# Router logits in PSUM banks of their own, taking turns with transposes, energies and attend passes

## The diff under test

The logits of batches 0 and 1 go to the bank `ps_a[0]`, of batch 2 to `ps_e[2]`, of batch 3 they stay in `ps_r`; projections, attend passes and transposed probabilities swap banks for it. On TensorE each `logits` call stands between other work: after a projection, after an energy matmul, between the products of an attend pass. The third attend pass of a step waits for the router's exponential, which has to read the logits from its bank. On ScalarE `shift_rows(b, 0)` stands ahead of `router_exp`; on VectorE `residual(b, 0)` stands ahead of `compare` and `choose`, the one-hots and the table of batch b-2 move from the end of a step into the next one (except in the last full step), and in the last step the norm stands ahead of `select`. `store_weights` stands later on GpSimd. Cut to its core:

```diff
         ps_r = bank("ps_r", [P, 512])
-        ps_qk = [[ps_a[1], ps_a[0]] if b == 1 else [ps_e[2], ps_e[0]] for b in range(NB)]
+        ps_qk = [[ps_a[1], ps_e[0]] if b == 1 else [ps_e[2], ps_e[0]] for b in range(NB)]
         ps_energy = [ps_e[2], ps_e[0], ps_e[1], ps_e[2]]
-        ps_av = [ps_a[1], ps_a[0], ps_e[0], ps_e[1]]
+        ps_av = [ps_a[1], ps_e[0], ps_a[0], ps_e[1]]
         ps_av_last = [ps_a[1], ps_e[0], ps_e[1], ps_a[0]]
         ps_pT = [[ps_t[0][:], ps_t[1][:]] + [i[:].rearrange("p (t m) -> p t m", t=T) for i in two]
-                 for two in [(ps_e[0], ps_e[1])] + [(ps_a[0], ps_e[2])] * (NB - 1)]
+                 for two in [(ps_a[0], ps_e[1])] + [(ps_e[0], ps_e[2])] * (NB - 1)]
         ps_gt = ps_e[2][:, 0:F].rearrange("p (k m) -> p k m", k=KF)
-        ps_logit = ps_r[:, 0:T * E].rearrange("p (t e) -> p t e", e=E)
+        ps_logit = [bank[:, 0:T * E].rearrange("p (t e) -> p t e", e=E) for bank in (ps_a[0], ps_a[0], ps_e[2], ps_r)]
         ps_cum = ps_r[:, 64:64 + T * E].rearrange("p (t e) -> p t e", e=E)
...
                 top(b + 1, 0)
+                top(b + 1, 1)
                 if b > 1:
-                    route_weights(b - 2)
-                top(b + 1, 1)
+                    row_hots()
+                    col_hots(b - 2)
                 inverse(b + 1, 0)
                 top(b + 1, 2)
-                if b > 1:
-                    add_table(b - 2)
                 inverse(b + 1, 1)
...
                 top(b + 1, 3)
+                if b > 1:
+                    route_weights(b - 2)
+                    add_table(b - 2)
                 norm1(b, 1)
...
                     norm1(b + 1, 0)
+                residual(b, 0)
                 compare(b - 1)
                 choose(b - 1)
-                residual(b, 0)
                 residual(b, 1)
...
                 residual(b, 3)
-                row_hots()
-                col_hots(b - 1)
                 if b < NB - 2:
                     norm2(b, 1)
+                else:
+                    row_hots()
+                    col_hots(b - 1)
...
                 candidates(0)
+                norm2(b - 1, 1)
+                select(0)
                 residual(b, 0, True)
-                select(0)
-                norm2(b - 1, 1)
                 take_blocks(0)
...
                 act.wait_ge(logits_done, T * (b + 1))
-                nc.scalar.activation(ez[:], ps_logit, ACT.Exp, scale=-1.0).then_inc(ez_ready, 1)
+                nc.scalar.activation(ez[:], ps_logit[b], ACT.Exp, scale=-1.0).then_inc(ez_ready, 1)
...
                 evacuate_xnT(b - 1, 1, 1)
-                exponentials(b + 1, 0)
                 normalise(b - 1, 2)
                 normalise(b - 1, 3)
+                exponentials(b + 1, 0)
+                evacuate_xnT(b - 1, 2, 0)
                 exponentials(b + 1, 1)
+                evacuate_xnT(b - 1, 3, 1)
                 exponentials(b + 1, 2)
-                evacuate_xnT(b - 1, 2, 0)
-                evacuate_xnT(b - 1, 3, 1)
                 exponentials(b + 1, 3)
+                shift_rows(b, 0)
                 router_exp(b - 1)
-                shift_rows(b, 0)
                 shift_rows(b, 1)
...
             def step(b):
-                if b > 1:
-                    store_weights(b - 2)
                 scales2(b - 1, 1)
...
                 normalise_probs(b + 1, 3)
+                if b > 1:
+                    store_weights(b - 2)
                 scales2(b, 0)
...
                 for k in range(KN):
-                    mm = nc.tensor.matmul(ps_logit[:, t, :], xnT[:, t % 2, k, :], wg_sb[:, k, :],
+                    mm = nc.tensor.matmul(ps_logit[b][:, t, :], xnT[:, t % 2, k, :], wg_sb[:, k, :],
                                           start=(k == 0), stop=(k == KN - 1))
...
-            def attend(b, t, last=False, under=None):
+            def attend(b, t, last=False, between=None):
...
                     pe.wait_ge(x2_ready, T * (b - 1) + min(t + 2, T))
-                elif t >= 2:
-                    pe.wait_ge(exp_done, T * (b + 1) + t)
+                elif t == 2 and b > 0:
+                    pe.wait_ge(ez_ready, b)
+                elif t > 0:
+                    pe.wait_ge(exp_done, T * (b + 1) + max(t, 2))
                 p_hi, p_lo = probsT_hi[b % 2], probsT_lo[b % 2]
...
                                               start=(n == 0 and k == 0), stop=(n == 2 and k == KN - 1))
-                    if n == 1 and under:
-                        under(0)
+                    if between and n < 2:
+                        between(n)
                 mm.then_inc(av_done, 1)
...
                 transpose_xn(b - 1, 0, 0)
+                project(b + 1, 1)
                 pe.wait_ge(x2_ready, T * (b - 1) + 3)
-                project(b + 1, 1)
+                logits(b - 1, 0)
                 transpose_xn(b - 1, 1, 1)
-                for i in range(3):
-                    energies(b + 1, i)
+                energies(b + 1, 0)
+                logits(b - 1, 1)
+                energies(b + 1, 1)
+                energies(b + 1, 2)
+                transpose_xn(b - 1, 2, 0)
+                energies(b + 1, 3)
+                transpose_xn(b - 1, 3, 1)
                 if b > 1:
                     fill_table(b - 2)
-                energies(b + 1, 3)
-                pe.wait_ge(table_ready, b)
-                for t in range(2):
-                    logits(b - 1, t)
-                for t in range(2, T):
-                    transpose_xn(b - 1, t, t - 2)
-                for t in range(2, T):
-                    logits(b - 1, t)
-                attend(b, 1)
+                logits(b - 1, 2)
+
+                def last_logits(n):
+                    if n == 0:
+                        logits(b - 1, 3)
+
+                attend(b, 1, between=last_logits)
                 attend(b, 2)
                 transpose_probs(b + 1)
+                pe.wait_ge(table_ready, b)
                 ranks(b - 1)
...
             def last_step(b):
+
+                def listing(n):
+                    logits(b - 1, n)
+                    if n == 0:
+                        rank_candidates(0)
+                    else:
+                        list_blocks(0)
...
                 fill_table(b - 2)
-                attend(b, 2, True, rank_candidates)
-                list_blocks(0)
-                attend(b, 3, True)
+                attend(b, 2, True, listing)
+                attend(b, 3, True, lambda n: transpose_xn(b - 1, n + 2, n))
+
+                logits(b - 1, 2)
                 pe.wait_ge(slots_ready, 1)
-                for t in range(2):
-                    logits(b - 1, t)
-                for t in range(2, T):
-                    transpose_xn(b - 1, t, t - 2)
-
                 expert = expert_of(0)
...
                     pe.wait_ge(w13_loaded[k], 16)
-                logits(b - 1, 2)
                 turn(0, 0)
...
             project(1, 0)
+            pe.wait_ge(exp_done, 2)
             project(1, 1)
```

## The computation

```python
q = einsum(ctx, Wq) + bq; k = einsum(ctx, Wk) + bk          # D = 128
attention = softmax(einsum('bnd,bmd->bnm', q, k), axis=-1)  # 512 x 512 per batch
x = x + tanh(g_xattn) * einsum('bln,bmn->blm', layernorm(x), attention)
h = layernorm(x)
w = sigmoid(h @ Wg.T); top 2 of 8 experts by w + bias; weights normalised to sum 1
y = sum over chosen e of w_e * (silu(h @ W1[e].T) * (h @ W3[e].T)) @ W2[e].T   # F = 256
x = x + tanh(g_ffn) * y
```

## Where the time went without the edit

| | |
|---|---|
| measured time, median of 3 | 343.66 us (343.52 to 346.31) |
| the profiled execution's own time | 345.52 us |
| its span in the profile | 343.7 us |
| mean granted clock of TensorE | 0.968 |
| busy: PE, DVE, ACT, POOL | 95%, 56%, 43%, 49% |
| step 1 of the attention (38.7 to 67.1 us), idle of PE longest | 0.34 us, for ACT (keys) |
| step 2 (67.1 to 103.6 us), idle of PE longest | 0.90 us, for ACT (normalised rows) |
| last step (103.6 to 119.9 us), idle of PE longest | 0.78 us, for DVE (one-hots) |

### One profiled run, no edit

The page is one execution under the profiler, slowest core; times in us unless marked ns, Lnnn a source line. Parts: engine busy times, 40 slices in busy tenths (PEclk is TensorE's granted clock), DMA queues, the critical chain, the costliest instruction groups (busy, mean ns, idle before and its releaser), DMA issues.

```text
span 343.7 us, 5435 instructions
## 1 busy us (share of the span) xinstructions
PE 327.5 (95%) x1579; PEld 239.6 (70%) x1579; DVE 192.4 (56%) x475; ACT 148.2 (43%) x262; POOL 167.6 (49%) x176
## 2 busy tenths in 40 slices
PE   8999999998999899999999998999999999999992
PEld 5458668757887845576767676787778778778761
DVE  2496468985998428847986738334334433432430
ACT  2648474535544344747635642223332322323320
POOL 2735714713494602551865763644553664454323
PEclk9999998996799879999999999999999999999999
DMA  7969799196913491663157376455656655654544
GB/s 198 390 228 433 248 334 416 52 302 212 416 72 105 103 326 62 151 105 59 36 117 127 63 131 118 75 112 89 124 100 122 100 96 115 114 95 103 92 62 61
DMA packets 22300, 53.82 MB, mean 157 GB/s; under 512 B 3872, under 2 KB 3904, under 8 KB 21248
## 3 DMA queue, kind: packets, MB, share of 16 engines
q0 software_dynamic: 8800, 20.64, 33.4%
q1 hardware_dynamic: 13472, 32.83, 26.6%
HBM read 33.74 MB, written 19.73 MB: 156 GB/s over the span
## 4 chain that ended last, share of the span: by engine, by line
PE 78%; DVE 12%; issue 3%; ACT 2%; DMA 2%; POOL 1%; POOLq 1%; DVEq 0%; SPq 0%; ACTq 0%
PE ps_e L1431 33%; PE ps_a L1458 7%; PE ps_a L1453 6%; PE ps_t L1326 5%; PE ps_a L1316 4%; PE ps_a L1461 4%; PE ps_r L1266 3%; PE ps_e L1316 3%; PE ps_e L1441 3%; PE ps_e L1244 3%; PE ps_e L1233 2%; PE ps_a L1463 2%; DVE split_ops L485 1%; DVE st L522 1%; DMA plain_ops<-ctx_cols 1%
## 5 line engine op out<-in xcount | busy, mean ns | idle before, releaser
L1174 POOL DMA_INDIRECT out<-plain_ops,slot_tok x39 | 65.7, 1685 | 78.6 <-ACT plain_ops L1019 38.5
L753 DVE SCALAR_TENSOR_TENSOR plain_ops<-plain_ops,probs_xg,ps_e 128x256 f32<-128x256 f32 x39 | 18.7, 480 | 85.0 <-ACT plain_ops L1013 83.2
L1158 POOL DMA_INDIRECT probs_xg<-xn_dram,slot_tok x39 | 45.3, 1161 | 21.1 <-issue 13.1
L1013 ACT ACTIVATE plain_ops<-ps_e 128x256 f32<-128x256 f32 x39 | 15.0, 384 | 81.9 <-PE ps_e L1431 81.9
L1019 ACT COPY plain_ops<-ps_a 128x512 f32<-128x512 f32 x39 | 22.9, 587 | 42.4 <-PE ps_a L1463 28.4
L1431 PE MATMUL ps_e<-split_ops 128*128 x136 | 38.6, 344 | 0.0
L1431 PE MATMUL ps_e<-w,split_ops 128*128 x128 | 35.7, 397 | 0.0
L1458 PE MATMUL ps_a<-w,plain_ops 128*128 x52 | 26.8, 596 | 2.1 <-DVE before L765 2.1
L1431 PEld LDWEIGHTS ps_e<-split_ops 128*128 128x128 f32 x136 | 25.6, 188 | 4.6 <-issue 1.9
L1431 PEld LDWEIGHTS ps_e<-w,split_ops 128*128 128x128 f32 x128 | 24.1, 188 | 5.7
L1431 PE MATMUL ps_e<-w,turned 128*128 x56 | 28.0, 633 | 0.0
(11 more groups left out here) (204 smaller groups left out, 661.7 us busy)
## 6 DMA issues: line engine op xcount, KB each, us to landing
w<-w SPq DMA_DIRECT2D x4, 2048.0 KB, 12.2
xT_sb<-x_cols SPq DMA_DIRECT2D x4, 1024.0 KB, 6.5
w<-w SPq DMA_DIRECT2D x4, 1024.0 KB, 7.9
w<-x_rows SPq DMA_DIRECT2D x4, 512.0 KB, 8.1
rows_sb<-x_rows SPq DMA_DIRECT2D x4, 512.0 KB, 8.8
out<-w SPq DMA_DIRECT2D x4, 512.0 KB, 5.4
xn_dram<-xn_even SPq DMA_DIRECT2D x4, 512.0 KB, 4.4
out<-rows_sb SPq DMA_DIRECT2D x4, 512.0 KB, 6.8
```

The lines of the kernel that those rows point to most:

```text
L1158: nc.gpsimd.indirect_dma_start(xg[:, buf, :], None, xn_dram[0:rows, :], bass.IndirectOffsetOnAxis(ap=slot_tok[:, j:j + 1], axis=0)).then_i ...
L1174: nc.gpsimd.indirect_dma_start(out[0:rows, :], bass.IndirectOffsetOnAxis(ap=slot_tok[:, j:j + 1], axis=0), y_sb[:, par, :], None, compute_ ...
```

## Expected

TensorE was taken to bound the attention steps, losing time to idle gaps and half clock. The terms 2.3 + 0.5 + 3 - 4.0 gave about +1.8 us, so 345.5 us, with a range of 339.5 to 350 us.

## Timing with the edit

Slower: a run takes 2.4% more time than it did.

The changed kernel took 352.46 us (median of 4 runs, 351.84 to 354.15), the kernel before 344.11 us (median of 4, 343.52 to 346.31): 1.0239 times as long, 95% interval 1.018 to 1.0297. The profiled executions are 6.3 us apart (spans 350.0 and 343.7 us, own times 351.84 and 345.52 us); the changed kernel's is the fastest of its four.

The account below looks back on a forecast made before the run.

Parts of the forecast that it names:

- two new waits: Attention steps: the third attend pass waits for the router's exponential, later transposes of probabilities for the second residual.
- The wait for the exponential: First full step: the exponential, behind the shift of rows, ends near 57.5 us; the third pass began at 56.45 us before.
- The second residual behind compare and choose: First full step: transposes wait for it, so the last attend pass starts 2 to 3 us later; 2.3 us in the sum.
- The same chain in the next step: Next step: the chain comes out even to 1 us later; 0.5 us in the sum.
- The chain pushes the one-hots back by about 3 us in the last step: Last step: one-hots, for which table matmuls already waited 0.78 us, come about 3 us later; 3 us in the sum.
- The last step would then save 1.9 us of gaps and slow logits and 2.1 us in the first hidden matmuls: Last attention step and first hidden matmuls: these two savings, 4.0 us off the sum.
- The other side: Attention steps: exponential comes in time, choosing hides under the pass, most clock and gaps return: 336 us; faster by over 1%: 0.2.
- what I had allowed it (1.7, 3.4 and 2.1 us): TensorE's half-clock losses: 1.7 us at 50 to 56 us, some 3.4 us from 82 us, 2.1 us in first hidden matmuls.
- the gaps, which I had put at 4 us in all: TensorE's idle gaps in the attention steps, about 4 us; with the clock, a perfect interleave would give back some 12 us.

## Review

### Why the prediction was right on its two new waits and wrong on the last step

The forecast was slower by 1.8 us, at 345.5 us with a range of 339.5 to 350 us; the kernel got slower by 8.35 us, to 352.46 us, outside the range. The step that failed is a saving of 1.9 us in gaps and slow logits of the last attention step: that stretch grew by 2.4 us instead, at a granted clock of 0.57 for half its length. The main cause of the outcome is a chain that the change closed across four engines: the third attend pass writes the bank that held the logits and waits for the router's exponential; the exponential stands on ScalarE behind the shift of rows; compare and choose, 3.6 us (58.69 to 62.29 us in step 1), are held by it, and on VectorE by the first residual, which now stands ahead of them and waits for the same shift (it started at 58.02 us, after 3.92 us of idle time); and the later transposes of probabilities need the second residual behind them. With the exponential moved back ahead of the shift alone the kernel took 1.018 times the time before, with compare and choose moved back alone 1.020 times, with both moved back 0.9935 times, against 1.024 for the change itself; all ten runs with both moved back (342.49 to 349.92 us) were faster than every run with one moved back on the same chip (350.69 us and more). The same two orders undone in a kernel with the one-hots back in their places took 343.17 to 343.96 us, against 346.94 to 355.42 us with the one-hots alone back. In the profiles, which are 6.3 us apart, the chain shows as 2.3 us in step 1 and 0.6 us in step 2; another 2.4 us stand in the last step, where the half clock fell, and 0.8 us at the start.

**The wait for the exponential: right.** I said that the exponential would end near 57.5 us in step 1 and that the third pass, which began at 56.45 us, would wait for it. It ended at 58.1 us and TensorE stood still for 3.50 us. Counted from the start of the step, the pass began only 0.94 us later than before, as TensorE had got there sooner.

**The second residual behind compare and choose: right in size, but not with the clock up.** I said that the last attend pass of step 1 would start 2 to 3 us later although the clock stays up. Step 1 grew from 28.42 to 30.74 us, 2.32 us, against 2.3 us in the sum. The clock did not stay up: it was 0.65 from 58.22 to 62.43 us, and the third pass took 4.37 us instead of 2.96 us. In the trace the growth is made of the later start of that pass (0.94 us) and its half clock (1.41 us), with no wait for the second residual. That residual ended at 63.08 us and the transposes that need it began at 63.30 us, so at full clock TensorE would have waited for it instead, and the near-exact sum is in part luck. The link itself is real: with the exponential moved back alone, the wait in front of the pass went and a 4.01 us wait for the second residual took its place. What I had not seen is that the exponential is not alone in holding compare and choose: the first residual holds them just as long.

**The same chain in the next step, even to 1 us later: right in size.** Step 2 grew by 0.60 us; the sum had 0.5 us. TensorE stood still for 3.96 us there instead of 1.94 us. Against that, the clock, as (1 - granted clock) x length, took 3.4 us (0.65 over 9.77 us) instead of 5.2 us (0.84 over 18.05 us and 0.85 over 15.59 us).

**The chain pushes the one-hots back by about 3 us in the last step: the wait came, 1.1 us smaller, and the chain is not shown to be its cause.** The wait for them grew from 0.78 to 2.71 us; from the first attend pass of that step to the table matmuls it took 6.56 us (104.52 to 111.08 us) against 4.63 us (100.77 to 105.40 us), 1.9 us more. With the two orders undone and the one-hots back in their places, the chain was gone and the wait was 2.71 us all the same, the stretch 6.55 us. VectorE was busy for 6.38 us of it: it was done with the one-hots 0.6 us later than in the kernel before (105.93 against 105.34 us), while TensorE was there 1.3 us sooner.

**The last step would then save 1.9 us of gaps and slow logits and 2.1 us in the first hidden matmuls: this step failed.** The second half came: from the first to the second hidden matmuls 7.09 us became 5.09 us, 2.0 us. The first did not: from the table matmuls to the first hidden matmuls it took 14.45 us before (105.40 to 119.85 us) and 16.87 us after (111.08 to 127.95 us), 2.4 us more where I had 1.9 us less, an error of 4.3 us. The gaps did go: TensorE stood still for 0.08 us of that stretch instead of 0.92 us. The term that failed is the slow work. I had counted that stretch at full clock, because the logits no longer came in a run. In the trace of the changed kernel the granted clock was 0.57 from 111.08 to 119.57 us and 0.82 from there to 127.95 us, so (1 - 0.57) x 8.49 = 3.7 us and 1.5 us were lost there, 5.2 us. The kernel before lost 1.4 us in the same stretch (0.81 over 7.21 us) and 2.1 us from the first to the second hidden matmuls (0.71 over 7.09 us), 3.4 us. So the half clock had not been removed but moved ahead, from the hidden matmuls into the attend products, and this step lost more of it than before. Over the whole span it came out even, as TensorE's busy time tells in one number: 327.5 us before, 327.7 us after. With the last step alone in its old order the kernel took 351.75 us: that step was 3.4 us shorter, and the first to second hidden matmuls, at half clock, took 2.9 us more. What decides where the half clock falls stays open. The Trainium skill, page "TensorE: Matmul & The Clock Gate", section "What's actually happening", says that the gate passes either half or all of the pulses, released by activity. The trace agrees in the two levels: eight logits matmuls took 1.71 us in the window at 0.57 and 0.95 us at 1.00. A forecast that credits a return of the clock has to say where TensorE stays busy instead.

**What the forecast left out.** The start, up to the first projection of step 1, came 0.83 us later (38.71 to 39.54 us), of which nothing was in the sum. The six kernels of the experiments have the same program up to there as the changed one and reached that point at 38.72 to 39.77 us, so single profiles scatter by 1 us there, and how much of the 0.83 us comes from the change is not shown. And the profiled execution of the kernel before was itself 1.4 us above the median of its runs, while that of the changed kernel was the fastest of four, so the medians are 8.35 us apart and the profiles 6.3 us. The profiles' difference adds up: 1.8 forecast, + 4.3 for the last step, + 0.8 at the start, - 1.1 for the one-hots, + 0.4 in small terms (0.1 in step 2, 0.1 in the hidden matmuls, 0.2 in the rest) is 6.2 us, against 6.3 us.

**The other side.** The strongest case for faster was that exponential and choosing hide under other work and most of the clock and the gaps come back, at 336 us. With both orders undone and the one-hots back the exponential comes in time (TensorE does not wait for it) and the clock did come back, 0.993 against 0.968 in the profiles. The kernel then took 343.69 us, on a chip where the kernel before took 346.44 us: faster by 0.9%, not by 2%. TensorE's busy time fell by 7.2 us, from 327.5 to 320.3 us, but its idle time grew by 5.4 us, from 16.2 to 21.6 us: 2.7 us for the one-hots, 2.1 us for normalised probabilities, 1.7 us each for normalised rows and for a residual, and smaller waits. So the clock was worth what I had allowed it (1.7, 3.4 and 2.1 us), and the gaps, which I had put at 4 us in all and saw closed, grew. No run separates the breaking up of the logits from the other orders that remain of the change.

TensorE has to wait for a read of 32 columns because the attend pass writes 512 columns of the same bank, the whole of it, and would overwrite the logits before they are read. The Trainium skill, page "PSUM — Partial Sum Buffer", section "PSUM bank collisions raise a hardware error", goes further: two engines must not touch one bank in the same partitions at once, and guards go by bank (and group of 32 partitions), not by address. No run here tried it without the guard.

### What to carry to other kernels

A small result that moves into a bank which a large matmul writes next turns its reader into a gate for that matmul: follow the reader back on its own engine, and count what stands ahead of it there. When an operation is held by two things that end together, undo both before judging either: here the one alone turned a wait of 3.50 us into one of 4.01 us a pass later, the other alone changed no wait, and both together were 2.4 to 2.6% faster than either. And do not credit a lost clock as a saving because the slow stretch was reordered: here the busy time of the bounding engine stayed at 327.5 and 327.7 us. Where it did fall, to 320.3 us with the orders undone, waits for VectorE, ScalarE and GpSimd took back 5.4 of the 7.2 us.

### What the runs showed of the hardware that I had not expected

The half clock falls at other places in kernels that differ by one order, and does not follow the length of the idle wait ahead of it in any simple way. After an idle wait of 2.71 us the last step of the changed kernel ran at 0.57 for 8.5 us. After 1.13 us (exponential moved back alone) and 1.43 us (one-hots moved back alone) it ran at 1.00 throughout, and the step took 17.25 and 17.51 us instead of 23.43 us. With the exponential moved back alone the half clock lay in the two steps ahead, which took 3.9 and 1.6 us longer than in the changed kernel. After 2.71 us in the kernel with both orders undone and the one-hots back it ran at 1.00 for a while and then at 0.58 from 111 to 115 us:

```profile
111.00:115.00 4.00, 4.00 (x15) 3.11 (x15) 3.45 (x10) 1.52 (x2) 2.12 (x3) 0.58 0.14 22
```

It also varies between runs of one and the same program. On one chip the kernel before took 344.76 to 344.86 us in three runs with a mean granted clock of 0.977, and 345.97 to 348.40 us in the ten with 0.963 to 0.968. The clock loss is not paid one for one: 0.013 of 344 us is 4.5 us, and the usual difference was 1.7 us. What decides where the half clock falls stays open; no run isolated it.
